# Dense attention: the running maximum split in two, and the projected output weighted and added on VectorE

### What is the reference?

```python
q = (x @ Wq).reshape(b, t, H, DH).transpose(0, 2, 1, 3)
kv = (x @ Wkv).reshape(b, t, 2, H, DH).transpose(2, 0, 3, 1, 4)
k, v = (kv[0], kv[1])
attn = jax.nn.softmax(jnp.einsum('bhid,bhjd->bhij', q * DH ** -0.5, k), axis=-1)
out = jnp.einsum('bhij,bhjd->bhid', attn, v)
proj = jnp.einsum('bhtd,hde->bhte', out, Wo) + bo[None, :, None, :]
return jnp.einsum('bhte,bth->bte', proj, scores)
```

### Which lines change?

Two maxima run side by side, one for even and one for odd units; they start at the third and fourth unit with the copies of the first and second in `P`. The join after the eighth unit has two steps, one over 128x1024 and one over 128x512. The reciprocal goes to SBUF (`rz`). The weighting of the projected tiles on ACT and their addition to `acc` on POOL become four operations on DVE that read the PSUM tile, multiply by the weight and add to `acc`.

```diff
--- before.py
+++ after.py
@@ -2299,17 +2299,17 @@
 
 
     QUADS, UNITS, AHEAD, NEXT, RING, SLOTS = 2 * CPB, 8, 12, 2, 16, 2
-    N, PER_MAX = QUADS * UNITS, UNITS
+    N, PER_MAX = QUADS * UNITS, UNITS - 2
     with Scope(nc, "da") as sc:
         q, k = sc.sb("q", [128, 2, S]), sc.sb("k", [128, 2, S])
         v = sc.sb("v", [128, 2, ST, DH3])
         P = sc.sb("P", [128, RING, 2, CH])
-        run, top = sc.sb("run", [128, 2, CH]), sc.sb("top", [128, 2, CH])
+        run, top = sc.sb("run", [128, 2, 2, CH]), sc.sb("top", [128, 2, CH])
         neg = sc.sb("neg", [128, 2, 4])
         ones_f = sc.sb("ones_f", [128, 2])
         psum, zs = sc.sb("psum", [128, 2, CH]), sc.sb("zs", [128, 2, CH])
-        w = sc.sb("w", [128, 2, 4])
-        o_sb, y = sc.sb("o_sb", [128, 2, CH]), sc.sb("y", [128, 4, 128])
+        rz, w = sc.sb("rz", [128, 4]), sc.sb("w", [128, 2, 4])
+        o_sb = sc.sb("o_sb", [128, 2, CH])
         s_ps, lift = sc.ps("s_ps", [128, SLOTS, 2, CH]), sc.ps("lift", [128, 2, CH])
         o_ps, x_ps = sc.ps("o_ps", [128, CH]), sc.ps("x_ps", [128, CH])
         loaded, cleared = [sc.sem("loaded0"), sc.sem("loaded1")], sc.sem("cleared")
@@ -2317,8 +2317,8 @@
         turned, neg_ready, spread, shifted = sc.sem("turned"), sc.sem("neg_ready"), sc.sem("spread"), sc.sem("shifted")
         exped, weighed, pooled = sc.sem("exped"), sc.sem("weighed"), sc.sem("pooled")
         zs_ready, z_ready, z_read = sc.sem("zs_ready"), sc.sem("z_ready"), sc.sem("z_read")
-        o_copied, y_ready, y_scaled, y_added = sc.sem("o_copied"), sc.sem("y_ready"), sc.sem("y_scaled"), sc.sem("y_added")
-        inverted, alone, sp_waits, pool_waits = sc.sem("inverted"), sc.sem("dve_waits"), sc.sem("sp_waits"), sc.sem("pool_waits")
+        o_copied, y_ready, y_added = sc.sem("o_copied"), sc.sem("y_ready"), sc.sem("y_added")
+        own, alone, sp_waits, pool_waits = sc.sem("dve_step"), sc.sem("dve_waits"), sc.sem("sp_waits"), sc.sem("pool_waits")
         act_waits, pe_waits = sc.sem("act_waits"), sc.sem("pe_waits")
         N_DMA = 5
 
@@ -2343,7 +2343,7 @@
 
         def maxima_through(it, g):
 
-            return quad_of(it, g) * PER_MAX + (PER_MAX if g % UNITS == UNITS - 1 else g % UNITS)
+            return quad_of(it, g) * PER_MAX + max(g % UNITS - 1, 0)
 
         def heads(eng, emit):
             emit(0, range(-AHEAD, N, 2), N * NH3)
@@ -2415,7 +2415,7 @@
 
                 def z_sums(it, g):
                     n = quad_of(it, g)
-                    reach(pe, y_scaled, n)
+                    reach(pe, y_added, n)
                     pe.wait_ge(zs_ready, n + 1)
                     for t in range(4):
                         mm = pe.matmul(x_ps[:, 2 * t:2 * t + 2], zs[:, g // UNITS % 2, t * 128:(t + 1) * 128], ones_f[:, :], start=True, stop=True)
@@ -2456,7 +2456,7 @@
             @block.scalar
             def _(act):
                 def keep(it, g):
-                    if g % UNITS == 0:
+                    if g % UNITS < 2:
                         act.wait_ge(scored, unit(it, g + 1))
                     else:
                         act.wait_ge(maxed, maxima_through(it, g))
@@ -2474,20 +2474,9 @@
                     reach(act, y_ready, n - 1)
                     act.activation(o_sb[:, g // UNITS % 2, :], o_ps[:, :], ACT.Copy).then_inc(o_copied, 1)
 
-                def scale_y(it, g):
-                    n = quad_of(it, g)
-                    act.wait_ge(y_ready, n + 1)
-                    act.wait_ge(z_read, n + 1)
-                    reach(act, y_added, n)
-                    for t in range(4):
-                        ins = act.activation(y[:, t, :], x_ps[:, t * 128:(t + 1) * 128], ACT.Copy, scale=w[:, g // UNITS % 2, t:t + 1])
-                    ins.then_inc(y_scaled, 1)
-
                 def emit(it, steps, limit):
                     for g in steps:
                         first = isinstance(it, int) and it == 0
-                        if g % UNITS == 6 and (g > 6 or not first and g == 6):
-                            scale_y(it, g - 6 - UNITS)
                         for x in scored_in(g, limit):
                             keep(it, x)
                         if g % UNITS == UNITS - 2 and g >= 0:
@@ -2496,17 +2485,9 @@
                             exp(it, x)
 
                 heads(act, emit)
-                scale_y(NH3 - 1, N - UNITS)
 
             @block.gpsimd
             def _(pool):
-                def add(it, quad):
-
-                    tile = quad % QUADS * 4
-                    pool.wait_ge(y_scaled, it * QUADS + quad + 1)
-                    at = acc[:, tile:tile + 4, :]
-                    pool.tensor_tensor(at, at, y[:, :, :], ALU.add).then_inc(y_added, 1)
-
                 def emit(it, steps, limit):
                     for g in range(N):
                         quad, u = g // UNITS, g % UNITS
@@ -2526,39 +2507,34 @@
                                 pool.wait_ge(z_ready, it * QUADS + (quad - 1))
                             wait(pool, pooled, it * N + (g + 1), pool_waits)
                             pool.tensor_tensor(zs[:, quad % 2, :], psum[:, 0, :], psum[:, 1, :], ALU.add).then_inc(zs_ready, 1)
-                            if not (first and quad == 0):
-                                add(it, quad - 1)
 
                 heads(pool, emit)
-                add(NH3 - 1, QUADS - 1)
 
             @block.vector
             def _(dve):
                 dve.memset(ones_f[:, :], 1.0).then_inc(cleared, 1)
+                steps_done = Steps(dve, own)
 
                 def maxima(it, g):
 
                     u = g % UNITS
-                    if u == 0:
+                    if u < 2:
                         return
                     dve.wait_ge(scored, unit(it, g + 1))
-                    if u == 1:
-                        wait(dve, copied, unit(it, g))
-                        dve.tensor_tensor(run[:, :, :], s_ps[:, g % SLOTS, :, :], P[:, (g - 1) % RING, :, :], ALU.max).then_inc(maxed, 1)
-                    elif u < UNITS - 1:
-                        wait(dve, maxed, quad_of(it, g) * PER_MAX + (u - 1))
-                        dve.tensor_tensor(run[:, :, :], s_ps[:, g % SLOTS, :, :], run[:, :, :], ALU.max).then_inc(maxed, 1)
+                    if u < 4:
+                        wait(dve, copied, unit(it, g - 1))
+                        other = P[:, (g - 2) % RING, :, :]
                     else:
-                        wait(dve, maxed, quad_of(it, g) * PER_MAX + (u - 1))
-                        reach(dve, spread, quad_of(it, g) - 1)
-                        dve.tensor_tensor(lift[:, g // UNITS % 2, :], s_ps[:, g % SLOTS, 0, :], run[:, 0, :], ALU.max).then_inc(maxed, 1)
-                        dve.tensor_tensor(run[:, 1, :], s_ps[:, g % SLOTS, 1, :], run[:, 1, :], ALU.max).then_inc(maxed, 1)
+                        wait(dve, maxed, quad_of(it, g) * PER_MAX + (u - 3))
+                        other = run[:, u % 2, :, :]
+                    dve.tensor_tensor(run[:, u % 2, :, :], s_ps[:, g % SLOTS, :, :], other, ALU.max).then_inc(maxed, 1)
 
                 def join(it, g):
                     n = quad_of(it, g)
                     wait(dve, maxed, n * PER_MAX + PER_MAX)
+                    steps_done(dve.tensor_tensor(run[:, 0, :, :], run[:, 0, :, :], run[:, 1, :, :], ALU.max))
                     reach(dve, turned, n - 1)
-                    dve.tensor_tensor(top[:, g // UNITS % 2, :], lift[:, g // UNITS % 2, :], run[:, 1, :], ALU.max).then_inc(joined, 1)
+                    dve.tensor_tensor(top[:, g // UNITS % 2, :], run[:, 0, 0, :], run[:, 0, 1, :], ALU.max).then_inc(joined, 1)
 
                 def negate(it, g):
                     n = quad_of(it, g)
@@ -2578,14 +2554,28 @@
                     n, quad = quad_of(it, g), g // UNITS % QUADS
                     head = it + g // N
                     dve.wait_ge(z_ready, n + 1)
-                    dve.reciprocal(x_ps[:, 8:12], x_ps[:, 0:8:2]).then_inc(inverted, 1)
-                    wait(dve, inverted, n + 1, alone)
+                    dve.reciprocal(rz[:, :], x_ps[:, 0:8:2]).then_inc(z_read, 1)
+                    wait(dve, z_read, n + 1, alone)
                     tile = (quad // CPB) * ST + (quad % CPB) * 4
-                    dve.tensor_tensor(w[:, quad % 2, :].unsqueeze(2), x_ps[:, 8:12].unsqueeze(2),
-                                      s[:, tile:tile + 4, bass.ds(head, 1)], ALU.mult).then_inc(z_read, 1)
+                    steps_done(dve.tensor_tensor(w[:, quad % 2, :].unsqueeze(2), rz[:, :].unsqueeze(2),
+                                                 s[:, tile:tile + 4, bass.ds(head, 1)], ALU.mult))
+
+                def add(it, g):
+                    quad = g // UNITS % QUADS
+                    dve.wait_ge(y_ready, quad_of(it, g) + 1)
+                    first_tile = (quad // CPB) * ST + (quad % CPB) * 4
+                    for t in range(4):
+                        tile = acc[:, first_tile + t, :]
```

(10 more changed lines are left out.)

### Where does the old version spend its time?

One profiled execution on the slowest core, in us unless ns is written; L12 is line 12 of the kernel. 1 busy time (PEld: TensorE's weight loads), 2 busy tenths in 40 slices (PEclk: granted clock), 3 DMA queues, 4 the chain that ended last, 5 costly groups with the idle time before them and its releaser, 6 DMA issues. The chain is left out here.

```text
span 6705.5 us, 79559 instructions
## 1 busy us (share of the span) xinstructions
PE 4798.7 (72%) x21771; PEld 1647.6 (25%) x21771; DVE 5105.6 (76%) x6384; ACT 4635.3 (69%) x6699; POOL 1909.9 (28%) x1305
## 2 busy tenths in 40 slices
PE   5799987689658778333332587887885788888887
PEld 2233332233212222000000122222222333333332
DVE  5799995443757665589897599999994688888887
ACT  3566664424535446799898599999993587777786
POOL 0277762000110000000000000000000488888888
PEclk7899998889769989655555799999997899999999
DMA  0000000000041121100000332223321211111110
GB/s 19 27 1 0 0 0 18 16 0 0 17 114 39 22 54 26 26 0 0 4 0 29 59 46 39 39 41 42 44 39 23 44 26 25 32 31 32 32 32 13
DMA packets 205380, 176.27 MB, mean 26 GB/s; under 512 B 145522, under 2 KB 186750, under 8 KB 196830
## 3 DMA queue, kind: packets, MB, share of 16 engines
q1 hardware_dynamic: 205038, 172.33, 13.2%
HBM read 121.05 MB, written 51.23 MB: 26 GB/s over the span
## 5 line engine op out<-in xcount | busy, mean ns | idle before, releaser
L2183 DVE TENSOR_REDUCE cs_neg<-cs_s_ps 128x1 f32<-128x1024 f32 x1024 | 1185.2, 1215 | 80.7 <-PE cs_s_ps L2047 59.5
L2101 ACT ACTIVATE cs_E<-cs_s_ps,cs_neg 128x1024 f32<-128x1024 f32 x1024 | 1137.3, 1116 | 83.5 <-DVE cs_neg L2183 75.9
L2523 POOL TENSOR_TENSOR da_psum<-da_psum,da_P 128x1024 f32<-128x1024 f32 x384 | 908.5, 2366 | 189.6 <-ACT da_P L2469 138.0
L2465 ACT ACTIVATE da_P<-da_s_ps 128x1024 f32<-128x1024 f32 x512 | 515.1, 1036 | 183.5 <-DVE da_run L2547 85.1
L2469 ACT ACTIVATE da_P<-da_P 128x1024 f32<-128x1024 f32 x512 | 535.9, 1068 | 150.5 <-DVE da_P L2575 133.0
L1474 PE MATMUL hypb_o_ps<-hypb_P,hypb_vq 128*32 128x512 f32 (+3 forms) x640 | 194.4, 932 | 607.6 <-DVEq L1865 404.1
L2575 DVE TENSOR_TENSOR da_P<-da_P,da_lift 128x1024 f32<-128x1024 f32 x512 | 599.5, 1213 | 2.0 <-PE da_lift L2412 2.0
L2047 PE MATMUL cs_s_ps<-cs_q,cs_k 64*128 64x512 bf16 x2048 | 401.3, 396 | 275.0 <-ACT cs_E L2101 232.5
L2387 PE MATMUL da_s_ps<-da_q,da_k 64*128 64x512 f32 x2048 | 528.1, 634 | 93.7 <-ACT da_P L2465 78.0
L2058 PE MATMUL cs_r_ps<-cs_E,cs_w 128*32 128x512 f32 x4096 | 552.0, 613 | 2.4 <-POOL cs_w L2143 0.9
L673 POOL TENSOR_TENSOR scan_hC<-scan_h,scan_c_sb 128x512 f32<-128x512 f32 x256 | 401.1, 1586 | 497.5 <-DVE scan_h L710 497.5
(11 more groups left out here) (449 smaller groups left out, 9486.0 us busy)
## 6 DMA issues: line engine op xcount, KB each, us to landing
da_q<-qf SPq DMA_DIRECT2D x32, 512.0 KB, 8.8
da_k<-kf SPq DMA_DIRECT2D x32, 512.0 KB, 10.7
cs_q<-q_parts SPq DMA_DIRECT2D x384, 32.0 KB
cs_k<-k_parts SPq DMA_DIRECT2D x384, 32.0 KB
qf<-cs_side_sb SPq DMA_DIRECT2D x32, 256.0 KB, 3.4
kf<-cs_side_sb SPq DMA_DIRECT2D x32, 256.0 KB, 4.5
vf<-cs_side_sb SPq DMA_DIRECT2D x32, 256.0 KB, 5.2
da_v<-vf SPq DMA_DIRECT2D x16, 512.0 KB, 11.9
```

The costliest lines, as they stand in the source:

```text
L2101: act.activation(E[:, seg.slot(t, E_RING), h, :], s_ps[:, seg.slot(u, RING, 2), :], ACT.Exp, bias=neg[:, g, j, h:h + 1], accum_out=z[:, g, ...
L2183: dve.tensor_reduce(neg[:, g, j, h:h + 1], s_ps[:, seg.slot(u, RING, 2), :], AX.X, ALU.max, negate=True).then_inc(maxed, 1)
L2465: act.activation(P[:, g % RING, :, :], s_ps[:, g % SLOTS, :, :], ACT.Copy).then_inc(copied, 1)
L2523: pool.tensor_tensor(psum[:, :, :], psum[:, :, :], P[:, g % RING, :, :], ALU.add).then_inc(pooled, 1)
```

### How long did it take before?

| | before |
|---|---|
| median of three runs | 6707.33 us |
| lowest to highest | 6686.67 to 6707.41 us |
| profiled execution, its time | 6707.41 us |
| its span | 6705.5 us |
| busy PE / DVE / ACT / POOL | 4798.7 / 5105.6 / 4635.3 / 1909.9 us |
| da_P copy (L2465), exponential (L2469), shift (L2575), each x512 | 515.1, 535.9, 599.5 us |
| POOL sums into da_psum (L2523) x384 | 908.5 us |

### What did the forecast say?

With VectorE, TensorE, GpSimd and ScalarE busy 253, 253, 252 and 233 of 300 us, none was full and work order counted. Net +0.9 to +1.0 us a group times 64 gave about +60 us, 6767; forecast 6765 us, range 6705 to 6810.

### Faster or slower?

Slower: a run takes 3.7% more time than it did.

| | before | changed |
|---|---|---|
| median | 6697.77 us (4 runs) | 6946.71 us (4 runs) |
| lowest to highest | 6686.67 to 6707.41 us | 6929.59 to 6952.69 us |
| ratio to before | | 1.0368, 95% interval 1.0339 to 1.0397 |
| span of the profiled execution | 6705.5 us | 6943.0 us |

The changed kernel is 249 us slower. The forecast was 6765 us, some 60 above the 6707 us known then, with 6810 us as the upper bound. The direction held, the size did not.

A forecast was written before the change was run, and what follows sets the result against it.

The forecast's parts named there:

- The direction: Whole kernel: slower, at a chance of 0.80, against 0.08 for within 0.3% and 0.12 for faster by over 0.3%.
- The join delays TensorE's turn (its transposition of the joined maxima) by 1.2 us: End of each group: the full join of 128x1024 on VectorE makes TensorE, already waiting 0.48 us, wait 1.2 us longer.
- The adds cost 1.2 us in the half where VectorE has no gap, and the net is +0.9 to +1.0 us a group: Third to seventh unit's maximum: four products with add cost 1.2 us, less about 0.1 of overlap; net about +60 us over 64 groups.
- the stretch from the turn to the third unit's maximum: Group's other half: the earlier projection gains 1.3 us against the join's 1.2 us delay, so it comes out 0.0 to 0.2 shorter.
- the 2.04 us of waiting for the copy: VectorE's idle time before the second unit's maximum, behind ScalarE's copy of the first, 133.0 us in all; the change removes it.
- the join's delay passes through TensorE: After the late turn, TensorE's work up to the next score takes some 7.5 us; VectorE then waits about 1.5 us for it.
- the strongest rival: TensorE takes the late turn without passing it on: -1.0 us a group, 6643 us; chance of faster by over 0.3%: 0.12.

### Why was the prediction wrong in its size?

**The outcome and its main cause.** The change made the kernel 249 us slower, from 6697.8 to 6946.7 us. The main cause is that three operations on VectorE take both operands from SBUF and now stand while GpSimd runs its sums, which read SBUF and take some 2.4 us each. TensorE waits for their results, and its clock falls behind the waits. With those sums cut to a few columns the changed kernel took 6690.2 us and the kernel before, cut alike, 6681.2: a difference of 9 us instead of 249. With GpSimd's work whole and only the operands moved, so that each VectorE operation in question reads one from PSUM, the changed kernel took 6758.6 us, although the maxima so rebuilt are two operations more. It was not that others waited for GpSimd's results: in the whole stage those waits come to 12.3 us in the changed kernel and 14.1 before. The Trainium skill states the rule, in "SBUF — State Buffer", section "SBUF: two separate sides": VectorE and GpSimd share a pair of ports under an exclusive lock, which a VectorE operation with two SBUF inputs needs while GpSimd reads SBUF, and whichever starts first keeps it for its whole instruction. The traces agree: a product of 128x4 lasted 2.19 us and ended 0.02 us after GpSimd's sum, for 0.16 us with one operand in PSUM; and where VectorE's step was first, GpSimd's sum lasted 3.11 us for 2.37.

**The join delays TensorE's turn (its transposition of the joined maxima) by 1.2 us.** This is the step that failed. The prediction charged 1.2 us for the join's new step of 128x1024 and nothing more for its last step, so it left that at the 0.69 us of before. Both lengths fit the shapes. But the 1225 ns come from an operation with both operands in SBUF in a stage where GpSimd is idle (busy 0.75 of 895 us), and the 0.69 us from a step with an operand in PSUM. Beside GpSimd's sums they took 1.51 and 2.45 us. So the top of the maxima, which TensorE waits for, came not 1.2 us later but 3.2: TensorE's wait before its turn rose from 0.48 to 3.66 us.

**The product that makes the weights.** The prediction put no term on it, which leaves it at the 0.16 us of before. It took 2.19 us, for the same reason: the diff moves the reciprocal from PSUM to SBUF. In the changed kernel this wait lies mostly in slack behind the late join: with it alone taken away the time stayed at 6948.9 us, and VectorE waited for scores instead. In the kernel before, which has no late join, the same move alone cost 167 us (6862.5), as the projection on TensorE waits for that product.

**The clock.** The prediction had no term for TensorE's clock. Before, 57 of 58 groups of 512 queries were granted the full clock; in the changed kernel 10 of 58. After an idle stretch of 3.66 us the turn and the scores ran mostly at 1.2 GHz: 1.11 us for 0.65 and 3.12 for 1.99. By "TensorE: Matmul & The Clock Gate", Part 1, of the Trainium skill, the throttled state is the default and activity releases it. The trace agrees on the release: the granted clock was back at 1.00 in the 4.2 us behind those scores.

**The sum, with what was measured.** This split is an estimate: no run held the clock up in the changed kernel. A group went from 21.47 to 25.53 us, +4.06. Of that, 0.2 is the added work (21.63 less 21.43 with the sums cut), 2.6 the waits for GpSimd (24.27 in groups at full clock, less 21.65) and 1.26 the clock (48 of 58 groups, at 25.79 less 24.27). Times 58 that is 235 us; the five stretches across the loop's turn make up the other 14 (168.2 us for 154.1). The spans of the two profiled executions differ by 237.5 only, as the time ahead of the first turn and behind the last was 12 us shorter in that of the changed kernel.

**The adds cost 1.2 us in the half where VectorE has no gap, and the net is +0.9 to +1.0 us a group.** The mechanism was there but too dear. The four products with add took 1.12 us, as estimated. But with GpSimd's sums cut alike in both kernels the net was 0.2 us. Two terms were too small, read here from one group of each kernel in the first pass of the loop. The two maxima of a step no longer wait for each other: with the sums cut, the shift starts 2.26 us after the maxima start, for 2.47 in the kernel before, cut alike, and over the gapless half the 1.12 us of adds lengthened the time by 0.64 only (10.09 for 9.45). And the stretch from the turn to the third unit's maximum fell from 8.75 to 7.07 us, by 1.7 where 1.3 was counted, against a turn delayed by 1.0 us where 1.2 was counted. In this pair the three cancel (21.55 and 21.57 us); in the later passes a group takes 21.72 us for 21.49, and where those 0.2 us come from was not traced.

**What held.** The direction; that the 2.04 us of waiting for the copy would go; and that the join's delay passes through TensorE. With the sums cut, where the turn comes 1.0 us late, TensorE waits some 1.5 us for it and VectorE then 1.48 us for the third unit's scores, where 1.5 was forecast. That also refutes the strongest rival, a kernel 1.0 us a group faster because TensorE takes the late turn without passing it on: the mean group was 0.2 us longer. With GpSimd's sums whole the direction came from the waits and the clock, which the prediction did not have; its own net of 0.9 to 1.0 us was not seen. So the right direction is luck in the main. That work taken from ScalarE and GpSimd gives nothing back was not tried alone.

**What stays open.** With each join step and the weights' product reading one operand from PSUM, the kernel's 6758.6 us still lie 61 us above before. The traces put some 24 us on longer groups at full clock (21.88 us for 21.46, with one more step in the join), some 42 on a clock that fell in 27 of 58 groups, 1.57 us each, and 5 on the stretches across the loop's turn. That is 10 us too much, of which nothing is known but that the time ahead of the first turn differed by up to 14 us between the profiled executions. No run kept the clock up with that join, so the share of the clock rests on the windows alone.

### What carries over to other kernels?

Before a VectorE operation is moved or its output goes from PSUM to SBUF, look at what GpSimd does at that moment: an operation with both operands in SBUF can last as long as GpSimd's instruction, however small it is, and one operand in PSUM avoids that. Take a duration from a row only if its operands lie in the same memories and its neighbour engines are as busy. And when a change makes TensorE wait for some microseconds in every round, price the rounds at the lower clock too: here that was an estimated 1.3 of 4.1 us.

### What did the runs show of the hardware?

- A VectorE product of 128x4 took 0.16 us with an operand in PSUM and 2.19 us with both in SBUF beside a GpSimd sum of 2.35 us; with small GpSimd sums both kinds took 0.16 to 0.17 us.
- It works both ways: GpSimd's sum of 128x1024 took 3.11 us instead of 2.37 when VectorE's step with both operands in SBUF, 1.32 us long, had begun 0.40 us before it.
- Products with add that take one operand from PSUM and one from SBUF took 0.34 us each beside GpSimd's sums and with them cut: no wait.
- TensorE's clock fell behind some turns and not behind others at the same idle stretch. In the kernel whose join and weights' product each read one operand from PSUM, two neighbouring turns both came after 1.82 us of idle time: behind one the granted clock was 1.00, behind the other 0.53. In the changed kernel with GpSimd's sums cut the stretch was 1.4 to 1.6 us in nearly every group, and 57 of 58 groups kept the full clock.
